# Two attention layers over sorted edges: the steps of three engines written out, and the score banks of the next unit filled inside the sums of a unit

### Which function is being tuned?

```python
# third layer: 4 heads of 32 features          # fourth layer: 4 heads of 128 features
e = leaky_relu(a_s[src] + a_d[dst], 0.2)       # scores per edge and head
m = segment_max(e, dst)
e = exp(e - m[dst])
denom = segment_sum(e, dst)
agg = segment_sum(xw[src] * (e / denom[dst])[:, :, None], dst)
```

### Which lines change?

Three things are changed in `stage_edge_attention`, for both layers. The loop of PE, ScalarE and VectorE is written out over all 104 groups and two steps more, so that every count that a semaphore is awaited at, and every buffer number, is a constant. VectorE reads the block numbers four at a time for each group, with no fourteen at the head of a round. On PE the fill of a unit's banks becomes a function, `fill`; the fill of unit 0 stands ahead of the first step, and in step u the fill of unit u+1 stands between the two tiles of the sum of unit u-9 (or alone, where there is no sum yet).

```diff
-        def over_steps(eng, step):
-
-            def body(i, start, end):
-                for r in range(LOOP):
-                    step(LOOP * i + r, r, i, r if start else GROUPS, GROUPS - 1 - r if not end else LOOP - 1 - r)
-            over_bodies(eng, body, GROUPS // LOOP)
+        def over_steps(step):
+
+            for g in range(GROUPS + 2):
+                step(g, g % LOOP, g // LOOP, min(g, GROUPS), GROUPS - 1 - g)
...
-                def agg(g, r, i, v, first):
+                def fill(u):
+
+                    g, v = divmod(u, GU)
+                    if v == 0:
+                        pe.wait_ge(s_away.sem, s_away.at(g + 1))
+                        pe.wait_ge(s_spread.sem, s_spread.at(g + 1))
+                    if u >= NVB:
+                        pe.wait_ge(s_red.sem, s_red.at(u - NVB + 1))
+                    for t in range(2):
+                        o, j = vb[:, 2 * (v % NVB) + t, :], 2 * v + t
+                        pe.matmul(o, away[:, g % 2, j, :], a["masked"][:].rearrange("p h e -> p (h e)"), start=True, stop=False)
+                        mm = pe.matmul(o, a["tile"][:, j, :], spread[:, g % 2].rearrange("p h e -> p (h e)"), start=False, stop=True)
+                    mm.then_inc(s_bank.sem, 1)
+
+                def agg(g, r, i, v, first, behind):
...
                             mm = pe.matmul(pa[v % 2][:, 0:W + HEADS], oh[:, q, j, :], wr[:, q, j, :], start=t == 0, stop=t == 1)
+                        if t == 0 and behind is not None:
+                            fill(behind)
                     mm.then_inc(s_agg.sem, 1)
...
-                        if after >= 0:
-                            if v == 0:
-                                pe.wait_ge(s_away.sem, s_away.at(g + 1))
-                                pe.wait_ge(s_spread.sem, s_spread.at(g + 1))
-                            if not (before == 0 and v < NVB):
-                                pe.wait_ge(s_red.sem, s_red.at(u - NVB + 1))
-                            for t in range(2):
...
-                            mm.then_inc(s_bank.sem, 1)
+                        behind = u + 1 if u + 1 < UNITS else None
...
                         if v >= 1 and before >= 2:
-                            agg(g - 2, r - 2, i, v - 1, before == 2)
-                        if v == 0 and before >= 3:
-                            agg(g - 3, r - 3, i, GU - 1, before == 3)
-                over_steps(pe, step)
...
+                            agg(g - 2, r - 2, i, v - 1, before == 2, behind)
+                        elif v == 0 and before >= 3:
+                            agg(g - 3, r - 3, i, GU - 1, before == 3, behind)
+                        elif behind is not None:
+                            fill(behind)
+                fill(0)
+                over_steps(step)
+                agg(GROUPS - 1, LOOP - 1, GROUPS // LOOP - 1, GU - 1, False, None)
...
-                    if r == 0:
-                        held.clear()
-                        back = min(4 * before, 10)
-                        for at, b in enumerate(blocks_at(4 * g - back, back + GU)):
-                            held[at - back] = b
-                    elif own:
+                    if own:
                         for v, b in enumerate(blocks_at(4 * g, GU)):
-                            held[4 * r + v] = b
+                            held[4 * g + v] = b
```

More of the change, by code:

```diff
@@ L1860, in step @@
                             products(g - 2, r - 2, v, before == 2)
-                over_steps(act, step)
-                for x in range(2):
-                    step(GROUPS + x, LOOP + x, GROUPS // LOOP - 1, GROUPS, -1 - x)
+                over_steps(step)
             @block.tensor
@@ L1909, in step @@
                 def step(g, r, i, before, after):
-                    q = r % 2
                     for v in range(GU):
                         u = 4 * g + v
-                        if after >= 0:
-                            if v == 0:
-                                pe.wait_ge(s_away.sem, s_away.at(g + 1))
-                                pe.wait_ge(s_spread.sem, s_spread.at(g + 1))
-                            if not (before == 0 and v < NVB):
-                                pe.wait_ge(s_red.sem, s_red.at(u - NVB + 1))
-                            for t in range(2):
-                                o, j = vb[:, 2 * (v % NVB) + t, :], 2 * v + t
-                                pe.matmul(o, away[:, q, j, :], a["masked"][:].rearrange("p h e -> p (h e)"), start=True, stop=False)
-                                mm = pe.matmul(o, a["tile"][:, j, :], spread[:, q].rearrange("p h e -> p (h e)"), start=False, stop=True)
-                            mm.then_inc(s_bank.sem, 1)
+                        behind = u + 1 if u + 1 < UNITS else None
                         if v == 2 and before >= 1 and after >= -1:
@@ L1928, in step @@
                         if v >= 1 and before >= 2:
-                            agg(g - 2, r - 2, i, v - 1, before == 2)
-                        if v == 0 and before >= 3:
-                            agg(g - 3, r - 3, i, GU - 1, before == 3)
-                over_steps(pe, step)
-                for x in range(2):
-                    step(GROUPS + x, LOOP + x, GROUPS // LOOP - 1, GROUPS, -1 - x)
-                agg(GROUPS - 1, LOOP - 1, GROUPS // LOOP - 1, GU - 1, False)
+                            agg(g - 2, r - 2, i, v - 1, before == 2, behind)
[4 more added lines that the diff above has]
+                fill(0)
+                over_steps(step)
+                agg(GROUPS - 1, LOOP - 1, GROUPS // LOOP - 1, GU - 1, False, None)
             @block.vector
@@ L2042, in step @@
                     own = after >= 0
-                    if r == 0:
-                        held.clear()
-                        back = min(4 * before, 10)
-                        for at, b in enumerate(blocks_at(4 * g - back, back + GU)):
-                            held[at - back] = b
-                    elif own:
+                    if own:
                         for v, b in enumerate(blocks_at(4 * g, GU)):
-                            held[4 * r + v] = b
+                            held[4 * g + v] = b
                     for v in range(GU):
-                        u, at = 4 * g + v, 4 * r + v
+                        u = at = 4 * g + v
                         if own:
@@ L2071, in step @@
                             add(g - 2, v - 2, held[at - 10], before == 2)
-                over_steps(dve, step)
-                for x in range(2):
-                    step(GROUPS + x, LOOP + x, GROUPS // LOOP - 1, GROUPS, -1 - x)
+                over_steps(step)
                 for v in (2, 3):
-                    add(GROUPS - 1, v, held[4 * LOOP - 4 + v], False)
+                    add(GROUPS - 1, v, held[UNITS - GU + v], False)
         if skip is not None:
```

### What did one profiled run look like?

How to read it: one execution, slowest core, us unless ns; L and a number is a source line. 1 busy time by engine, 2 the same in 40 slices (tenths; PEclk the granted TensorE clock), 3 DMA queues, 4 the chain that set the end, 5 groups by cost and what they waited for, 6 DMA issues and landing times. The chain is left out here.

```text
span 7704.1 us, 125583 instructions
## 1 busy us (share of the span) xinstructions
PE 4782.2 (62%) x25719; PEld 3151.8 (41%) x25891; DVE 4564.2 (59%) x11835; ACT 3414.0 (44%) x10561; POOL 4865.7 (63%) x5473
## 2 busy tenths in 40 slices
PE   2000025555568888878888855555554678887887
PEld 1000024545456666656666633333333233333334
DVE  7333333333365555555555567777777688787885
ACT  1000014444422222222222227777774687787883
POOL 5777777777747777637777727666662655555540
PEclk9555556666689999989999979898996899999999
DMA  6111124544446666536666513333331222222220
GB/s 227 53 32 32 32 76 147 148 145 146 145 128 178 178 181 180 150 108 179 178 180 180 167 47 103 91 92 94 91 92 55 72 77 74 73 76 74 77 66 10
DMA packets 439773, 853.75 MB, mean 111 GB/s; under 512 B 114818, under 2 KB 174758, under 8 KB 438342
## 3 DMA queue, kind: packets, MB, share of 16 engines
q0 software_dynamic: 184768, 416.45, 20.0%
q1 hardware_dynamic: 250566, 418.57, 17.4%
q10 hardware_dynamic: 4032, 15.08, 0.5%
HBM read 704.40 MB, written 145.25 MB: 110 GB/s over the span
## 5 line engine op out<-in xcount | busy, mean ns | idle before, releaser
L1754 POOL DMA_INDIRECT rows<-t_both,src x1664 | 1625.2, 977 | 977.3 <-ACT wr L1844 624.6
L625 POOL DMA_INDIRECT rows<-t_mlp,src x1664 | 1573.1, 945 | 725.5 <-issue 390.3
L2055 DVE TENSOR_REDUCE tmax<-vb 128x4 f32<-128x1024 f32 x832 | 1014.9, 1220 | 409.5 <-PE vb L1922 241.0
L926 ACT ACTIVATE h<-hs 128x512 f32<-128x512 f32 x832 | 524.9, 631 | 1566.6 <-DVE hs L993 1440.9
L993 DVE TENSOR_TENSOR hs<-pp,rows 128x512 f32<-128x512 f32 x832 | 575.0, 691 | 974.6 <-DMA rows<-t_mlp,src 930.1
L1899 PE MATMUL pa<-wr,oh 128*128 128x512 f32 x1664 | 882.9, 647 | 268.6 <-DVE acc L2023 232.3
L1844 ACT ACTIVATE wr<-rows,w 128x128 f32<-128x128 f32 x3328 | 1004.7, 393 | 27.3 <-ACT w L1829 27.2
L517 POOL DMA_INDIRECT sorted_records<-rec,idx x782 | 760.2, 972 | 305.8 <-issue 238.2
L625 POOL DMA_INDIRECT rows<-t_rel,hw x832 | 785.0, 944 | 260.2 <-issue 230.1
L937 PE MATMUL pa<-h,oh 128*128 128x257 f32 x3328 | 881.1, 388 | 5.0 <-ACT h L926 5.0
L957 PE MATMUL pp<-wp,at 117*128 117x256 bf16 x3328 | 651.4, 277 | 365.0 <-DVE hs L993 344.5
(11 more groups left out here) (307 smaller groups left out, 7405.3 us busy)
## 6 DMA issues: line engine op xcount, KB each, us to landing
oht<-turned_onehots SPq DMA_DIRECT2D x416, 256.0 KB, 3.1
at<-attr_t SPq DMA_DIRECT2D x416, 156.0 KB
oh<-onehots SPq DMA_DIRECT2D x208, 256.0 KB, 2.9
at<-attr_t SPq DMA_DIRECT2D x416, 78.0 KB
onehots<-oh SPq DMA_DIRECT2D x104, 256.0 KB
turned_onehots<-oht SPq DMA_DIRECT2D x104, 256.0 KB
rows<-t_mlp,src POOLq DMA_INDIRECT x1664
rows<-t_both,src POOLq DMA_INDIRECT x1664, 2.6
```

Source lines behind the costliest of these rows:

```text
L625: pool.indirect_dma_start(out=self.rows[:, slot // GU, 2 * (slot % GU) + t, :], out_offset=None, in_=self.table, in_offset=bass.IndirectOf ...
L1754: pool.indirect_dma_start(out=rows[:, g % RING, 2 * v + t, :], out_offset=None, in_=table, in_offset=bass.IndirectOffsetOnAxis(ap=k["src"] ...
L2055: dve.tensor_reduce(tmax[:, v, :], vb[:, 2 * (v % NVB):2 * (v % NVB) + 2, :].rearrange("p t (h e) -> p h t e", h=HEADS), AX.XY, ALU.max).t ...
```

### What were the times without the change?

| what | value |
|---|---|
| median of three runs | 7718.41 us |
| the profiled execution, its span | 7705.8 us, 7704.1 us |
| busy over the span: PE, DVE, ACT, POOL | 4782.2, 4564.2, 3414.0, 4865.7 us |
| narrow pass, 5200 to 5400 us: PE, DVE, ACT, POOL busy | 118.23, 157.26, 152.19, 123.47 us |
| wide pass, 6700 to 6900 us: PE, DVE, ACT, POOL busy | 159.72, 157.56, 157.00, 115.14 us |
| granted TensorE clock in those two | 0.90, 0.96 |
| instruction queues q14 and q8 together | 407 packets, 3.65 MB |

### What happened to the run time?

Change in run time: -2.8%.

| | before | after |
|---|---|---|
| median | 7716.38 us | 7503.05 us |
| ratio, 95% interval | | 0.9721 (0.9705 to 0.9738) |
| span of the profiled execution | 7704.1 us | 7501.3 us |
| narrow pass, first to last reduction of a unit's scores | 1262.8 us | 1135.7 us |
| wide pass, the same | 1582.8 us | 1505.6 us |

The change is 213 us faster by the medians, now of four executions of each kernel. The two profiled executions differ by 202.8 us, of which 127 us came in the narrow pass (1262.8 less 1135.7) and 77 us in the wide one (1582.8 less 1505.6); the rest of the kernel is as it was.

What follows compares the result with a forecast made beforehand. No engine full; the ring between PE and VectorE sets the pace. Gains of 0.33 us a unit narrow and 0.34 wide, over 416 units each, give 137 + 141 = 278 us, so 7440 us, range 7320 to 7600 us.

Steps and rivals of the forecast that it cites:

- The pace is set by the ring between PE and VectorE: Both passes: no engine is full; the ring sets 3.09 us a unit narrow, 3.76 wide, VectorE's own work 2.4 and 3.0.
- The stops at the head of a loop's round: VectorE's issue time ahead of the reductions, 0.26 us a unit narrow and 0.16 wide; 0.22 and 0.15 counted as gain.
- The banks' wait: VectorE's wait for the banks, 0.14 us a unit narrow and 0.27 wide, goes almost wholly; net gain counted 0.11 and 0.19.
- a part would come back: Part of the banks' wait returns as waits for the later-ending sum and for ScalarE, which loses the fill as a cushion.
- Code that never repeats stops the engines: Three engines' unrepeated code: 104 stops of 5.72 us cost 595 us, not about 150; end near 8000 us; slower by over 0.3%: 0.09.

### Why the total was near and its two terms were not

**The main cause of the measured 213 us is the writing out of the steps.** With that part alone the kernel took 7483.0 us, 233 us less than before; with the loops kept and the fill inside the sum alone it took 7728.5 us. The fill inside the sum, as the change has it, costs 20 us on top of the written-out steps (7503.1 against 7483.0; the intervals of the two ratios just overlap, the executions themselves do not).

**The pace is set by the ring between PE and VectorE: right, with a link missing.** No engine was full, and a unit took 3.09 and 3.76 us against 2.4 and 3.0 us of VectorE's own work. The missing link is the load of the bf16 one-hots, which in the wide pass closes a second ring: sum, load, inverted one-hots, fill.

**The stops at the head of a loop's round: right mechanism, term too small.** The prediction counted 0.22 and 0.15 us a unit for the idle time that goes with the loop's heads, 154 us over the 416 units of each pass; measured with the writing out alone are 233 us, 79 more. 22 of the 79 were in its own rows: it held back 0.04 and 0.01 us a unit of the 0.26 and 0.16 for the reads of four block numbers, and after the change no more than 0.9 us of such idle time was left. For the rest, it read the stop by VectorE's idle time only. Behind each of the 24 stops PE had 7 or 10 us at a granted clock of 0.50 (the lower level, 1.2 GHz), and behind the one looked at a product of 512 columns took 0.63 us in place of 0.38. With the read of fourteen block numbers put back in the written-out kernel, 24 reads that are 2.84 us longer each cost 111 us, 4.6 us apiece. From 6000 to 7200 us, in the wide pass, the granted clock rose from 0.95 to 1.00 when the stops went. Of the other 123 us, the trace of before shows 55 as VectorE standing between the end of a round and its read of the block numbers, in the 20 heads that a jump back leads to and not in the four that it doesn't. How what is left divides between clock and register arithmetic was not measured.

The Trainium skill's page "Runtime: NRT & Kernel Launch", section "Instruction fetch mechanics", puts a register's load, there from HBM, at about 200 ns even in bulk. Here the numbers come from an on-chip tile: fourteen took 3.18 us, 227 ns each, which is near that figure, but four took 0.34 us, 86 ns each, which isn't. The same section says that a taken branch whose target lies outside the two pages held makes the engine fetch the target before it goes on; the 2.3 to 3.3 us behind each jump back, and nowhere else, fit it. No run here shows that fetch by itself.

**The banks' wait: this is the step that failed.** The prediction gave it 0.11 us a unit narrow and 0.19 wide, 125 us in all. Measured: 15 us gained in the narrow pass (1151.0 to 1135.7) and 33 lost in the wide one (1472.5 to 1505.6). The wait itself did shrink (in 800 us of the wide pass 58.2 us before, 54.2 with the writing out alone, 21.7 with the change), and the prediction did say that a part would come back, as waits for the sum and for ScalarE. The one for ScalarE came (PE stood 56.3 us for its float one-hots), but it was not what held the pass. What did was one it had not named, a wait of VectorE, 48.2 us in the same 800, for the load of the bf16 one-hots, whose buffer comes free only when a sum ends, and the sum ends later when the fill stands inside it. A third buffer for ScalarE's float one-hots took away ScalarE's wait for the sum and PE's for ScalarE, and gained nothing (7511.9 us). Making the inverted one-hots one unit later took away VectorE's wait and gave 7379.6 us, with a wide pass of 1378.3 us, 127 us shorter. The same move with the fill at the head gave 7473.2 us, so it is the early fill that needs it. In the kernel before this wait showed as 3.2 us in 800, and a wait of that size, just ended when its engine arrives, can be a deadline that a gain elsewhere runs into.

**Code that never repeats stops the engines: it did not come.** With a stop of 5.72 us once in two groups the end would have been near 8000 us. The issue time ahead of the reductions went from 155.3 us to 0.9 over both passes, and the instruction queues moved 3.68 MB against 3.65 MB. The long straight run of code was brought in without a wait that the trace shows ahead of the reductions.

So 7440 us was 63 us too low: the first term was 79 us too small (154 against 233), the second 145 us too large (125 against a loss of 20), which leaves 66 us of the forecast 278 not gained. That 7503 us lies so near is in part luck, as the two errors point opposite ways.

### What carries over to other kernels?

A hardware loop around finely coupled engines cost here, at each round, the jump and what was read into registers at its head; look in the trace for idle time with no cause that comes at equal distances, and count with it the low clock behind it. When a product is moved ahead inside PE's order, list what waits for the work that now ends later, loads into its buffers above all, and move their users too: here one moved instruction turned a loss of 20 us into a gain of 94. A short wait in the trace of before may be a deadline with no slack and not a small cost.

### What did the runs show of the hardware that was not expected?

- A register read of fourteen numbers took 3.17 to 3.21 us, one of four 0.34 us: 9 times as long for 3.5 times as many.
- Behind a loop's jump back VectorE stood for 2.3 to 3.3 us before its next read began, in all 20 cases; in the four heads without a jump back it did not.
- A stop of 4.8 us of PE was followed by about 6 us at a granted clock of 0.50, though PE had been at 1.00 in the stretch before it; all 24 stops were followed by a stretch at 0.50.
- Two layers' steps of three engines, written out over 104 groups each, moved hardly more instruction bytes than the loops did (3.68 MB against 3.65 MB).
